# One style product between two samples, a weight rounding behind a table change, transposes ahead of four products, five spare products left out

### Which function is being tuned?

```python
# layer 0: the branch that the sample's condition names, then a norm over features
out_nr  = gelu(x @ w1_nr + b1_nr) @ w2_nr + b2_nr
out_tsr = gelu(x @ w1_tsr + b1_tsr) @ w2_tsr + b2_tsr
out_sr  = gelu(gelu(x @ w1_sr + b1_sr) @ w2_sr + b2_sr) @ w3_sr + b3_sr   # w1_sr is 128 x 256
x = layernorm(x + where(c == 0, out_nr, where(c == 1, out_tsr, out_sr))) * gamma + beta
# layer 1: norm over features, norm over tokens, style of the sample, 2 of 8 experts for each token
h = layernorm(x) * ln_g + ln_b
h_norm = (h - mean_over_tokens) * rsqrt(var_over_tokens + 1e-8)
hyp = relu(subj_emb[id] @ hyp_w1 + hyp_b1) @ hyp_w2 + hyp_b2
sty = relu(hyp @ sty_w1 + sty_b1) @ sty_w2 + sty_b2
g, b = split(sty, 2)
h = h_norm * (softplus(g) + 1e-8) + b
combine = gates of the two largest of softmax(h @ router_w), made to sum to 1
eout = relu(h @ exp_w1[e] + exp_b1[e]) @ exp_w2[e] + exp_b2[e]            # e = 0..7, 512 hidden
x = x + sum over e of combine[e] * eout[e]
# layer 2: an adapter 128 -> 32 -> 128 with a 32 x 32 matrix per domain, then a norm; layer 3: a rotation
```

### Which lines change?

Five things are moved or left out. On ScalarE, `first_high(1)`, the rounding of the second expert's first weights, goes from between the Ln and the load of the Gelu table to behind `styled(0)`. On TensorE, `style_last` runs between the branch sums of sample 2 and sample 3, where it ran behind both. The transposes of samples 0 and 1 (`to_features(0)`) go ahead of the first product of group 2, where they stood behind it. The five spare products ahead of `second(2)`, whose results nobody reads, are left out with the wait in front of them. The second half of the adapter's products goes from behind the hidden product of chunk 42 to behind that of chunk 45.

```diff
@@ ScalarE
             A_(gln[:], gexp[:], ACT.Ln, bias=1.0).then_inc(style_ln, 1)
-            first_high(1)
             bring_in(ACT.Gelu)
             gelu(2, 0)
             gelu(2, 1)
             styled(0)
+            first_high(1)
             gelu(2, 2)
             gelu(2, 3)
@@ TensorE
-            def branch_parts(f):
+            def branch_parts(f, between=lambda: None):
...
                     M(y_part(b), hn[:, g, t], w2m[:, b, 0, :], start=False, stop=False)
                     M(y_part(b), ht[:, g, t], w2m[:, b, 1, :], start=False, stop=False)
+                    if b == lo:
+                        between()
...
             style_product(3)
-            branch_parts(1)
-            style_last()
+            branch_parts(1, style_last)
             branch_rest(1)
             pe.wait_ge(ld_xf[2], 16)
+            to_features(0)
             first(2, 0)
-            to_features(0)
             first(2, 1)
             first(2, 2)
             first(2, 3)
-            pe.wait_ge(style_pre, 1)
-            spare_products(SPARE_BANK, 5, ident)
             second(2)
...
-                if n == 42:
+                if n == 45:
                     pe.wait_ge(adapt_out, 1)
                     adapter_products(1)
```

### Where does the old version spend its time?

How to read it: one execution, slowest core, us unless ns; L and a number is a source line. 1 busy time by engine, 2 the same in 40 slices (tenths; PEclk the granted TensorE clock), 3 DMA queues, 4 the chain that set the end, 5 groups by cost and what they waited for, 6 DMA issues and landing times.

```text
span 145.1 us, 2189 instructions
## 1 busy us (share of the span) xinstructions
PE 137.0 (94%) x672; PEld 104.5 (72%) x672; DVE 92.5 (64%) x313; ACT 96.9 (67%) x180; POOL 26.5 (18%) x40
## 2 busy tenths in 40 slices
PE   6999998999999999999999979999999999999950
PEld 7876755999988656465667858888888588997540
DVE  0089697965997107379867994682755715943673
ACT  4352798973838906957799998999989753555010
POOL 4001111210023205022355020220220002220110
PEclk9999999999999999999999999999999999999995
DMA  4999940000007700440755379925245102460011
GB/s 106 236 367 441 430 197 0 0 0 0 5 7 229 194 10 0 75 72 5 177 191 85 63 210 265 294 51 120 65 91 104 36 0 55 86 139 16 0 36 36
DMA packets 7195, 16.30 MB, mean 112 GB/s; under 512 B 968, under 2 KB 2176, under 8 KB 6800
## 3 DMA queue, kind: packets, MB, share of 16 engines
q1 hardware_dynamic: 4816, 12.07, 24.3%
q0 software_dynamic: 1936, 3.43, 14.6%
q10 hardware_dynamic: 432, 0.67, 1.3%
HBM read 12.18 MB, written 0.57 MB: 88 GB/s over the span
## 4 chain that ended last, share of the span: by engine, by line
PE 68%; issue 9%; DVE 6%; ACT 5%; DMA 5%; POOL 3%; SPq 1%; DVEq 0%; ACTq 0%; POOLq 0%
PE bank L1266 12%; PE bank L1240 8%; PE bank L1244 8%; PE bank L1241 8%; PE bank L1257 5%; PE bank L1259 5%; PE bank L1258 5%; DMA xf<-x_feat 5%; POOL n_inv L472 2%; PE bank L1139 2%; PE bank L1270 2%; PE bank L1278 2%; PE bank L1285 2%; PE bank L1131 2%; PE bank L1221 1%
## 5 line engine op out<-in xcount | busy, mean ns | idle before, releaser
L597 ACT ACTIVATE w2m<-bank,wsm 128x512 f32<-128x512 f32 (+1 forms) x60 | 35.2, 610 | 11.1 <-PE bank L1244 10.4
L1240 PE MATMUL bank<-hsh,w1h 128*128 128x512 f32 (+1 forms) x80 | 35.1, 438 | 0.3 <-DVE hsh L856 0.3
L1244 PE MATMUL bank<-hsl,w1h 128*128 128x512 f32 (+1 forms) x80 | 28.0, 350 | 0.0
L1241 PE MATMUL bank<-hsh,w1l 128*128 128x512 f32 (+1 forms) x80 | 27.9, 348 | 0.0
L1266 PE MATMUL bank<-w2m,w2raw 128*128 128x256 f32 (+1 forms) x72 | 24.3, 451 | 0.0
L949 DVE TENSOR_TENSOR hidl<-w2m,hidh 128x1024 fp32r<-128x1024 f32 x12 | 14.7, 1223 | 14.9 <-ACT hidh L601 14.9
L601 ACT ACTIVATE hidh<-bank,wsm 128x512 fp32r<-128x512 f32 x32 | 22.2, 694 | 0.0
L472 POOL TENSOR_TENSOR n_inv<-n_v,expo 128x2 f32<-128x2 f32 (+1 forms) x12 | 10.1, 842 | 58.9 <-DVE n_v L780 58.9
L1240 PEld LDWEIGHTS bank<-hsh,w1h 128*128 128x128 f32 x80 | 15.0, 188 | 6.4 <-issue 3.4
L1241 PEld LDWEIGHTS bank<-hsh,w1l 128*128 128x128 f32 x80 | 15.1, 189 | 4.2 <-issue 2.4
L1244 PEld LDWEIGHTS bank<-hsl,w1h 128*128 128x128 f32 x80 | 15.0, 188 | 2.4 <-DVE hsl L858 0.4
(11 more groups left out here) (164 smaller groups left out, 211.7 us busy)
## 6 DMA issues: line engine op xcount, KB each, us to landing
xb<-gates_all SPq DMA_DIRECT2D x7, 256.0 KB, 3.5
cg<-gates_all SPq DMA_DIRECT2D x7, 256.0 KB, 3.9
branch<-z POOLq DMA_DIRECT2D x7, 256.0 KB, 4.3
w1raw<-w SPq DMA_DIRECT2D x1, 1536.0 KB, 10.4
w2raw<-w SPq DMA_DIRECT2D x1, 1536.0 KB, 14.6
branch<-x POOLq DMA_DIRECT2D x6, 256.0 KB, 4.0
rot<-rot_all SPq DMA_DIRECT2D x1, 1536.0 KB, 7.6
w1raw<-w SPq DMA_DIRECT2D x1, 512.0 KB, 7.7
```

The lines of the kernel that those rows point to most:

```text
L597: ins = A_(chunk(hid, n), src, ACT.Relu, bias=b)
L1240: M(o, w1h[w][:, cs], high, start=True, stop=False)
L1241: M(o, w1l[w][:, cs], high, start=False, stop=False)
L1244: M(o, w1h[w][:, cs], low, start=False, stop=True).then_inc(hid_mm, 1)
```

### What were the times without the change?

| | before |
|---|---|
| time, median of 3 | 147.26 us (146.96 to 147.62) |
| profiled execution, its time | 146.89 us |
| its span | 145.1 us |
| PE busy | 137.0 us (94%) |
| ACT busy | 96.9 us (67%) |
| DVE busy | 92.5 us (64%) |
| POOL busy | 26.5 us (18%) |

### Did it help?

Run time went down by 1.1%.

| | before | after |
|---|---|---|
| time, median | 147.15 us | 145.64 us |
| ratio, with its 95% interval | | 0.9889 (0.9866 to 0.9913) |
| profiled execution, its time | 146.89 us | 145.65 us |
| its span | 145.1 us | 143.8 us |
| PE busy | 137.0 us (94%) | 135.7 us (94%) |

The kernel is faster by 1.1%, which is 1.6 us of 147.15 (1.3 to 2.0); the ratio compares fast executions alone and so leaves out one slow execution of the changed kernel, of 147.66 us.

What follows compares the result with a forecast made beforehand. The prediction took TensorE, busy for 94% of the span, to bound the kernel. A chain shorter by 1.19 us plus 0.7 us of adapter wait made 1.9 us, counted as 1.8: 145.5 us, range 144.9 to 146.6 us.

Steps and rivals of the forecast that it cites:

- The two pieces of the chain: Before group 2's second product: style product ahead of sample 3's three products, 0.67 us; rounding before the Gelu table gone, 0.52 us.
- TensorE is free by then: Before group 2's second product: TensorE ends transposes and four first products at about 21.4 us, ahead of the start at 21.67 us.
- The spare products would have ended too late: Ahead of group 2's second product: spare products from 21.20 us on filled time that no longer exists; kept, they end too late.
- The adapter's wait of 0.7 us: At the adapter's products: moved behind three more chunks, they find the rows long copied, so TensorE's wait of 0.7 us goes.
- the strongest way to no gain: ScalarE, hardly idle between 76 and 100 us, can't follow an earlier TensorE, which waits and ends at about 147.2 us.
- The sum: Whole kernel: 1.19 us from the chain plus 0.7 us from the adapter's wait is 1.9 us, of which 1.8 is counted.

### Why was the prediction right?

The main cause is a shorter chain on ScalarE in front of the second product of group 2, which TensorE can follow because the spare products are gone: that product starts 1.19 us earlier, counted from the second product of group 1 (8.23 us against 9.42). The second cause is a wait of TensorE for the adapter rows, 0.75 us in its row, that is gone and gave about 0.7 us. Together they take 1.87 us off the profile behind the second product of group 1; the executions show 1.6 us (1.3 to 2.0) of 147.15.

1. *The two pieces of the chain, 0.67 and 0.52 us: right in size and place.* The last style product had stood behind the three products of sample 3. With it put back there, the second product of group 2 came 0.67 us later (8.90 against 8.23 us) and the rest took 0.68 us more. The rounding between the Ln and the Gelu table was an instruction that nothing needed yet, on the engine that the chain ran through. With it put back, the product came 0.52 us later (8.75 us) and the rest took 0.49 us more. The pieces add because they lie one behind the other on one chain: style product, Exp, table, Ln, table, Gelu. No wait of TensorE for the moved rounding stands in the trace.

   The chain is made largely of table loads, 1.28 us each in the trace. The Trainium skill, "ScalarE: Activation LUTs", section "What ACT_TABLE_LOAD costs", gives 1283 ns for a load, with which this trace agrees, and about 1380 ns of draining for every switch to another set besides. No row here shows that: in the kernel before the Exp ends at 18.02 us, the load runs from 18.04 us, and the Ln starts at 19.33 us. Where page and trace differ, the trace decides.

2. *TensorE is free by then: right.* The prediction worked out that TensorE ends the transposes and the four first products at about 21.4 us, and the Gelu lets the second product start at 21.67 us, about 0.3 us later. Measured, TensorE could have begun that product 0.22 us before it did. The changed kernel's profile seems to say otherwise, since its chain of waits steps from TensorE's own products to the second product. The weight load tells it: the engine's weight loading sat idle for 0.85 us until the Gelu had ended. With the transposes put back behind the first product TensorE came earlier and waited 0.54 us openly, and the second product again started 8.23 us behind that of group 1. So the transposes' move was worth nothing measurable in the time (0.9887 of the kernel before without it, and 0.9889 with it). It even made TensorE later, since a first product no longer fills the wait for the transposes' rows, 0.30 us of which is idle: without the move TensorE could have begun 0.70 us ahead of the product in place of 0.22 us. The prediction took the move along and didn't price the old order.

3. *The spare products would have ended too late: right.* Put back into the changed kernel, they delayed the second product to 9.13 us and cost 0.89 us of the rest, and left 0.3 of the 1.19 us. Left out of the kernel before, alone, they gained nothing: 147.28 against 147.43 us, ratio 0.9995 (0.9964 to 1.0026). They had lain inside the wait for the Gelu, and cost only when that wait was gone. So the parts of the change do not add: leaving them out is worth nothing measurable alone and 0.89 us behind the shorter chain.

4. *The adapter's wait of 0.7 us goes and does not come back: right for ScalarE, and in the size in part by luck.* The move alone took 0.72 us off the rest and gave 146.22 us, 0.9948 of the kernel before (0.9914 to 0.9983). The fear that ScalarE could not follow was the strongest way to no gain. It did not come true because TensorE's wait had cost ScalarE an idle time of 0.90 us of its own at 87.68 us; ScalarE got that back, and no later wait of TensorE for ScalarE stands in the trace. What did come back is 0.15 us for VectorE, which the prediction had not thought of: one product now starts right behind a remainder that VectorE ends at 86.27 us. From start to start the old wait had cost 0.83 us, more than the 0.75 us that its row shows, and the two errors cancel: 0.83 less 0.15 is the 0.7 us of the forecast.

5. *The sum.* 1.19 + 0.7 = 1.9 us was the sum, 1.8 us the forecast, 1.87 us the gain in the profile, and the medians differ by 1.51 us. What the medians lack is no larger than the interval of the executions (1.3 to 2.0 us) and the scatter of the start, and is not told apart from them: group 1's second product, ahead of all that was changed, started between 12.83 and 14.01 us in the eight profiles.

### What carries over to other kernels?

Trace the chain that releases the next product back to its start, and look on every engine that it crosses for instructions that stand in it without being part of it: a rounding of 0.52 us between two functions and three products of 0.22 us in front of a small one were each worth their full duration. Filler work in a wait was free here only as long as the wait was there, so whoever shortens the wait must take it out in the same step. A wait by which one engine starves another can go by moving the waiting instruction behind work that is ready, and the engine that was waited for got its own idle time back here. Before an instruction is moved ahead of others, reckon when its engine is ready in either order: the transposes' move took 0.48 us of slack and gave nothing.

### What did the runs show of the hardware?

A wait in front of a product holds its weight load as well. In the changed kernel the load of the second product's weights began at 22.21 us, only 0.03 us before the product, after 0.85 us without a load, though group 1's second product had read the same weights at 14.01 us. With the spare products in between and the Gelu done by then, the load began at 22.84 us, inside the run of spare products, and without idle time. The Trainium skill, "TensorE: Matmul & The Clock Gate", section "Step-by-step: what each phase is for", says that weight loads can be pulled ahead of matrix products in flight; the run with the spare products agrees. In the changed kernel, and with the transposes put back (1.34 us without a load), the load came 0.11 us behind the end of the Gelu for which the product waits, and not before.

The granted clock stayed at 1.00, the higher of the two levels, through the 1.50 us without a product that the kernel before had when its spare products were left out.
